# A two-layer graph kernel on one core: the column split of its neighbour lists moves from tiles 26 and 52 to 27 and 54, and the gathers of the last list cover 112 places

## The chip, the cores and the metric

The kernel runs on one core of one Trainium2 chip. The metric is the device time of one execution in microseconds (us), lower is better. The core has five engines with their own instruction streams, TensorE (PE), VectorE (DVE), ScalarE (ACT), GpSimd (POOL) and SyncE (SP), and 16 DMA engines that move data between the device memory and the on-chip memory.

## The reference, cut to what matters

`adj` is a 10000 x 10000 matrix of fp32 in which about two entries of a row besides the diagonal are not zero. It is given dense, so its 400 MB have to be read to find them.

```python
def reference(x, adj, item, W_item, b_item, W_user, b_user, W1):
    h = item @ W_item.T + b_item
    b = x @ W_user.T + b_user
    x = layernorm(x + relu(adj @ h + b))
    d = sum(adj, axis=1) ** -0.5
    A = d[:, None] * adj * d[None, :]
    return layernorm(x + relu(A @ x @ W1))
```

The second layer needs rows of the first layer's result, at the columns where `adj` has entries. So nothing of a row of the second layer that lies at a late column can be summed before the first layer has reached that column.

## The kernel before

**Tiles.** The 10000 rows are cut into 79 tiles of 128 (the last has 16). A program loop over `i` from 0 to 88 works as a pipeline that is written out by hand: in iteration `i` tile `i` is streamed in and scanned, tile `i - 1` is turned into lists of its entries, tile `i - 2` has its entries gathered, tiles `i - 4` to `i - 7` go through the first layer, and the rows of `y` (the first layer's result, multiplied by W1 and scaled) are stored to a scratch tensor in device memory (`y_scratch`).

**Lists.** The entries of a tile that lie off the diagonal are held in `CH = 3` lists, one for each band of columns, of up to 128 places each: place `p` of list `q` holds the column (`jall`), the row (`rall`) and the value (`vall`) of one entry. List 2 holds the first columns, list 1 the middle, list 0 the last; the bands are cut at the tiles in `BT`. A full tile has about 257 entries, some 86 in each list. Places past the end of a list hold an index out of range, and value 0. If any list is longer than it may be (`count_faults`), a flag makes all engines redo the work densely.

**Gathers.** POOL gathers through indirect DMAs, one for each list: `vraw` (the values, one word for each place), `G` (rows of `item`, layer 1) and `Gy` (rows of `y_scratch`, layer 2). Every one of the three kinds has 79 x 3 = 237 issues. One gathered list is multiplied by TensorE with a scatter matrix (`My`, made by DVE in `scatter2`) and so summed into the rows of its tile. Eight buffers `Gy` go around (`GRING`), and a gather waits until the list that used its buffer before has been multiplied.

**Order of the layer-2 lists.** A list may be gathered once all `y` rows of its band are stored (`LAST_TILE`). A planner at the head of the program sets out, for each iteration, which lists are taken early: up to 3 in one iteration (`EARLY`), and up to 4 in the iterations after the last tile has been streamed in (`LATE`), list 2 before list 1, and a tile only 8 iterations after it was streamed in. These stand in `early`, and POOL issues the early gathers of an iteration ahead of the gathers of tile `i - 2`. What is not early by iteration 86 is `rest_of`: the lists are gathered in the order of tiles after the loop, with all lists 0 among them, since list 0 needs the last tile's `y`. A tile's sum is closed there: TensorE adds the rest to what was summed early, ACT applies the relu, DVE and ACT the second layernorm, and SP stores four tiles at a time.

Of the kernel before, what the change touches and what calls it, by code (L numbers as in the profile page):

```python
# [5 lines left out]
P = 128  # L6
# [4 lines left out]
ALU = mybir.AluOpType  # L11
# [7 lines left out]
CH = 3  # L19
RING = 3  # L20
# [4 lines left out]
GRING = 8  # L25
# [7 lines left out]
def gnn_kernel(nc, x, adj, item, W_item, b_item, W_user, b_user, W1, out):  # L33
# [5 lines left out]
    N, D = x.shape  # L39
    assert D == P  # L40
    NT = -(-N // P)
# [11 lines left out]
    XG = -(-NT // XT)  # L53


    BT = (NT // 3, 2 * (NT // 3), NT)
    THR = (BT[1] * P, BT[0] * P, 0)
    LAST_TILE = (NT - 1, BT[1] - 1, BT[0] - 1)
    NS = CH + 1
# [38 lines left out]
    y_dram = nc.dram_tensor("y_scratch", (N, D), F32, kind="Internal").ap()  # L98
    adj_flat = adj.rearrange("a (b o) -> (a b) o", o=1)

    with ExitStack() as ctx:
        def sb(name, shape, dt=F32):
            return ctx.enter_context(nc.sbuf_tensor(name, shape, dt))
# [43 lines left out]
        iota_e = sb("iota_e", [P, P])  # L147
        entry_no = sb("entry_no", [P, CH])
        band_floor = sb("band_floor", [P, CH])
        halves = sb("halves", [P, SLOTS])  # L150
        top = [sb(f"top{b}", [P, SLOTS]) for b in range(2)]
        cidx = sb("cidx", [P, SLOTS], U32)
# [202 lines left out]
        batches = [list(range(b, min(b + OB, NFULL))) for b in range(0, NFULL, OB)] + [[NT - 1]]  # L355
        NSTORED = 16 * len(batches)

        NZERO = 12 + 3 * RING + GRING
        NCONST = 5
        NCST2 = 6  # L360

# [83 lines left out]
        @block.gpsimd  # L445
        def _(pool):
            pool.memset(ident[:, :], 0.0).then_inc(s_zero, 1)
            pool.memset(shift[:, :], 0.0).then_inc(s_zero, 1)
            pool.memset(before[:, :], 1.0).then_inc(s_zero, 1)
            pool.memset(ones_col[:, :], 1.0).then_inc(s_zero, 1)  # L450
            pool.memset(ones_m[:, :], 1.0).then_inc(s_zero, 1)
            pool.memset(eps_col[:, :], EPS).then_inc(s_zero, 1)
            pool.memset(diag[:, NFULL:NT], 1.0).then_inc(s_zero, 1)
            pool.memset(xall[:, NFULL, :], 0.0).then_inc(s_zero, 1)
            pool.memset(rs2[:, :], 1.0).then_inc(s_zero, 1)
            pool.memset(sgn_all[:, NFULL:NT, :], 0.0).then_inc(s_zero, 1)
            pool.memset(ring_step[:, :], RING * P * N).then_inc(s_zero, 1)
            for b in range(RING):
                pool.memset(tile_base[b][:, :], b * P * N).then_inc(s_zero, 1)
                pool.memset(G[b][:, :, :], 0.0).then_inc(s_zero, 1)  # L460
                pool.memset(own[b][:, :], 1.0).then_inc(s_zero, 1)
            for b in range(GRING):
                pool.memset(G2[b][:, :], 0.0).then_inc(s_zero, 1)
            pool.iota(iota_i, [[1, P]], base=0, channel_multiplier=0).then_inc(s_zero, 1)
            pool.wait_ge(s_zero, NZERO)
            pool.affine_select(out=ident[:, :], in_=ident[:, :], compare_op=ALU.not_equal, fill=1.0,
                               base=0, pattern=[[-1, P]], channel_multiplier=1).then_inc(s_const, 1)
            pool.affine_select(out=shift[:, :], in_=shift[:, :], compare_op=ALU.not_equal, fill=1.0,
                               base=1, pattern=[[-1, P]], channel_multiplier=1).then_inc(s_const, 1)
            pool.affine_select(out=before[:, :], in_=before[:, :], compare_op=ALU.is_gt, fill=0.0,  # L470
                               base=0, pattern=[[1, P]], channel_multiplier=-1).then_inc(s_const, 1)
            pool.iota(entry_no[:, :], [[0, CH]], base=0, channel_multiplier=1,
                      allow_small_or_imprecise_dtypes=True).then_inc(s_const, 1)
            pool.iota(row_key[:, :], [[P, NT]], base=1, channel_multiplier=1,
                      allow_small_or_imprecise_dtypes=True).then_inc(s_const, 1)
            pool.wait_ge(s_cst2, NCST2)

            def gather_y(c):
                t, q = order[c]
                known = min((LAST_TILE[q] + 1) * P, N)  # L480
                pool.wait_ge(s_L2, max(c - (GRING - 1), 0))
                pool.indirect_dma_start(G2[c % GRING][:, :], None, y_dram[0:known, :],  # L482
                                        bass.IndirectOffsetOnAxis(ap=jall[:, t * CH + q:t * CH + q + 1], axis=0),
                                        bounds_check=known - 1, oob_is_err=False).then_inc(s_G2[c % GRING], 16)

            seen = -1

            def wait_stored(t):
                for b in range(RING):
                    last = t - (t - b) % RING  # L490
                    if last >= 0:
                        pool.wait_ge(s_yst[b], stored(last))

            for i in range(ITERS):
                for t, q in early[i]:
                    if LAST_TILE[q] > seen:
                        seen = LAST_TILE[q]
                        wait_stored(seen)
                    gather_y(chunk_of[t, q])
                t = i - 2  # L500
                if live(t):
                    r = t % RING
                    pool.wait_ge(s_val, max(t - (RING - 1), 0))
                    pool.wait_ge(s_idx, t + 1)
                    pool.tensor_tensor(vix[r][:, :], rel[r][:, :], tile_base[r][:, :], ALU.add).then_inc(s_vix, 1)  # L505
                    pool.wait_ge(s_vix, 2 * t + 1)
                    pool.wait_ge(s_agg, max(t - (RING - 1), 0))
                    pool.tensor_tensor(tile_base[r][:, :], tile_base[r][:, :], ring_step[:, :],
                                       ALU.add).then_inc(s_vix, 1)
                    for q in range(CH):  # L510
                        pool.indirect_dma_start(vraw[r][:, q:q + 1], None, adj_flat,  # L511
                                                bass.IndirectOffsetOnAxis(ap=vix[r][:, q:q + 1], axis=0)
                                                ).then_inc(s_vg[r], 16)
                    for q in range(CH):
                        pool.indirect_dma_start(G[r][:, q, 0:D], None, item,  # L515
                                                bass.IndirectOffsetOnAxis(ap=jall[:, t * CH + q:t * CH + q + 1], axis=0),
                                                bounds_check=N - 1, oob_is_err=False).then_inc(s_G[r], 16)

            wait_stored(NT - 1)
            for c in range(NEARLY, NT * CH):  # L520
                gather_y(c)

            pool.wait_ge(s_flag, 1)
            faults = pool.value_load(flag[0:1, 0:1], min_val=0, max_val=1 << 20)
            with pool.If(faults == 0):
                pool.wait_ge(s_flag, 1)
            with pool.Else():
                pool.wait_ge(s_ost, NSTORED)
                pool.memset(feat[:, :, D:C], 1.0).then_inc(d_ones, 1)

                def store1(t, k, b, r0):
                    pool.wait_ge(L[0]["tile"][b], k + 1)
                    if r0 is TAIL0:
                        pool.wait_ge(d_x1st[1], 16 * PAIRS)
                        pool.wait_ge(d_yst[1], 16 * PAIRS)
                    pool.dma_start(x1_dram[bass.ds(r0, P), :], x1d[b]).then_inc(d_x1st[b], 16)
                    pool.dma_start(y_dram[bass.ds(r0, P), :], yd[b]).then_inc(d_yst[b], 16)

                tiles(pool, store1)

                def store2(t, k, b, r0):
                    pool.wait_ge(L[1]["tile"][b], k + 1)
                    if r0 is TAIL0:
                        pool.wait_ge(d_ost[1], 16 * PAIRS)
                    pool.dma_start(out[bass.ds(r0, P), :], x1d[b]).then_inc(d_ost[b], 16)

                tiles(pool, store2)
                pool.wait_ge(d_ost[0], 16 * (PAIRS + 1))
                pool.wait_ge(d_ost[1], 16 * PAIRS)
# [344 lines left out]
        def _(dve):  # L894
# [11 lines left out]
            def link(ins):  # L906
                need(mark(ins))
# [5 lines left out]
            nc.vector.memset(cs_all[:, :, 0], 0.0)  # L913
            for q in range(CH):
                nc.vector.memset(band_floor[:, q:q + 1], float(THR[q]))
            for b in range(RING):
                nc.vector.memset(G[b][:, :, D:C], 1.0)
            nc.vector.tensor_copy(iota_e[:, :], iota_i).then_inc(s_cst2, 1)
# [142 lines left out]
            def count_faults():  # L1061
# [15 lines left out]
                totals = bank[2][:, 0:NT * NS].rearrange("p (t s) -> p t s", s=NS)  # L1077
                link(nc.vector.tensor_copy(bad_cap, totals[:, :, 0:CH]))
                link(nc.vector.tensor_tensor(bad_cap, totals[:, :, 1:NS], bad_cap, ALU.subtract))
                link(nc.vector.tensor_scalar(bad_cap, bad_cap, float(P), None, ALU.is_gt))  # L1080
                nc.vector.tensor_reduce(bad[:, 1:2], arena[:, 3 * NT:3 * NT + NT * CH], AX_X, ALU.add)
                nc.vector.memset(bad[:, 2:3], 0.0).then_inc(s_fin, 1)

# [154 lines left out]
```

## Time and profile before

| | |
|---|---|
| median of 3 runs | 1346.96 us (1345.81 to 1349.74) |
| the profiled execution: its own time | 1347.68 us |
| the profiled execution: span from first to last instruction | 1345.9 us |
| busy: PE, DVE, ACT, POOL | 1052.1, 940.6, 874.3, 736.8 us |
| moved by DMA | 442.92 MB |

The span is what the rows of the profile add up to; the time of the execution is 1.8 us longer. A share of busy time is a mean over two very different stages, the streaming of `adj` and what is left after it, so the views below are cut by time.

### The profile page before, as it was taken

The page shows a single profiled execution, that of the slowest core. Times are in us where ns is not written, and L with a number is a line of the kernel's source. Part 1 is how long each engine was busy: PE and PEld are TensorE (multiplying, and loading weights), DVE is VectorE, ACT ScalarE, POOL GpSimd, SP SyncE. Part 2 cuts the span into 40 slices and gives each one's busy share as a digit, 9 for nine tenths or more (in the row PEclk, how much of TensorE's full clock was granted, in tenths as well). Part 3 has the DMA queues.
Part 4 walks back from the last instruction along what each step waited for, and adds up shares of the span by engine and source line. Part 5 has one row for each costly group of instructions (what it writes and reads, how often), then busy time and mean ns, then how long its engine had stood idle before and what let it go on. Part 6 is the DMA issues. An engine that isn't in the chain of part 4 may idle for free.

```text
span 1345.9 us, 20648 instructions
## 1 busy us (share of the span) xinstructions
PE 1052.1 (78%) x4983; PEld 688.5 (51%) x4983; DVE 940.6 (70%) x4978; ACT 874.3 (65%) x1210; POOL 736.8 (55%) x907
## 2 busy tenths in 40 slices
PE   3688788978889978887785888887877777767775
PEld 1345455545555555554553555554554554645553
DVE  2477757656867677786877677687777766666774
ACT  5677677757867777676776777677667766004553
POOL 1335344435443565665564454666657664677775
PEclk9677877777867787887879788689798986666665
DMA  9999999999999999999998999999999992112322
GB/s 376 385 407 409 348 411 406 363 392 407 407 351 409 408 343 405 404 376 344 408 404 325 409 406 371 393 403 403 337 407 400 404 354 49 27 34 60 86 79 55
DMA packets 121583, 442.92 MB, mean 329 GB/s; under 512 B 34722, under 2 KB 75418, under 8 KB 81460
## 3 DMA queue, kind: packets, MB, share of 16 engines
q1 hardware_dynamic: 76180, 410.50, 76.9%
q0 software_dynamic: 22752, 20.79, 5.6%
q10 hardware_dynamic: 22528, 10.25, 2.7%
q8 instruction: 45, 0.74, 0.2%
q14 instruction: 78, 0.64, 0.1%
HBM read 441.66 MB, written 10.24 MB: 336 GB/s over the span
## 4 chain that ended last, share of the span: by engine, by line
DMA 31%; PE 28%; issue 12%; DVE 12%; SPq 9%; ACT 4%; POOL 4%; ACTq 1%; POOLq 0%; DVEq 0%
DMA arena<-in_adj_dram 28%; PE bank L568 13%; SPq L383 5%; ACT signs L773 3%; POOL Gy L482 3%; DMA Gy<-y_scratch,jall 3%; SPq L373 3%; PE bank L596 2%; PE bank L587 2%; PE bank L620 1%; PE bank L640 1%; PE bank L621 1%; PE bank L690 1%; PE bank L614 1%; DVE agg L1018 1%
## 5 line engine op out<-in xcount | busy, mean ns | idle before, releaser
L773 ACT ACTIVATE signs<-arena 128x2500 bf16<-128x2500 f32 (+1 forms) x316 | 721.3, 2283 | 153.8 <-DMA arena<-in_adj_dram 148.7
L568 PE MATMUL bank<-signs,pow 128*128 128x500 bf16 (+1 forms) x1580 | 505.6, 462 | 212.8 <-ACT signs L773 212.1
L568 PEld LDWEIGHTS bank<-signs,pow 128*128 128x128 bf16 (+1 forms) x1580 | 156.6, 112 | 432.3 <-ACT signs L773 254.8
L482 POOL DMA_INDIRECT Gy<-y_scratch,jall x237 | 237.1, 1000 | 73.6 <-issue 66.7
L515 POOL DMA_INDIRECT G<-in_L_gnn_item_feat_dram,jall x237 | 237.6, 1003 | 72.2 <-issue 70.1
L511 POOL DMA_INDIRECT vraw<-in_adj_dram,vix x237 | 227.0, 958 | 74.6 <-issue 71.9
L505 POOL TENSOR_TENSOR vix<-rel,tile_base 128x3 uint32<-128x3 uint32 x79 | 14.8, 188 | 370.6 <-DVE vall L1001 333.0
L1018 DVE SCALAR_TENSOR_TENSOR agg<-own,diag,bank 128x129 f32<-128x129 f32 x79 | 27.5, 348 | 126.6 <-PE bank L596 126.5
L829 ACT ACTIVATE sq<-agg 128x2 f32<-128x2 f32 x79 | 16.0, 202 | 139.2 <-DVE agg L1027 139.2
L933 DVE COPY fields<-bank 128x19 f32<-128x19 f32 x79 | 14.0, 177 | 131.8 <-PE bank L581 131.7
L587 PEld LDWEIGHTS bank<-fields,steps_m 128*128 128x128 f32 x474 | 94.7, 268 | 21.2 <-issue 10.1
L690 PE MATMUL bank<-Gy,My 128*128 128x128 f32 x188 | 62.7, 433 | 32.9 <-DMA Gy<-y_scratch,jall 24.2
L596 PEld LDWEIGHTS bank<-G,M 128*128 128x128 f32 x474 | 80.4, 231 | 15.3 <-issue 5.3
L587 PE MATMUL bank<-fields,steps_m 128*128 128x20 f32 x474 | 83.6, 311 | 2.3 <-DVE steps_m L934 2.3
L1044 DVE TENSOR_SCALAR My<-iota_e,rall,vall 128x128 f32<-128x128 f32 x237 | 74.4, 353 | 12.5 <-PE bank L690 12.2
L596 PE MATMUL bank<-G,M 128*128 128x129 f32 x474 | 79.8, 314 | 0.0
L846 ACT ACTIVATE arena<-bank,scales 128x128 f32<-128x128 f32 x79 | 27.7, 363 | 79.5 <-PE bank L690 79.3
L1006 DVE TENSOR_SCALAR M<-iota_e,rall,vall 128x128 f32<-128x128 f32 x237 | 67.8, 342 | 3.2 <-DVE vall L1001 0.3
L690 PEld LDWEIGHTS bank<-Gy,My 128*128 128x128 f32 x188 | 43.2, 285 | 49.8 <-DVE My L1044 32.8
L792 ACT COPY aggT<-bank 128x128 f32<-128x128 f32 x79 | 20.6, 261 | 69.9 <-PE bank L614 68.4
L942 DVE TENSOR_REDUCE low_all<-bank 128x1 f32<-128x500 f32 x79 | 53.0, 671 | 15.7 <-PE bank L568 15.7
L640 PE MATMUL bank<-Gy,My 128*128 128x128 f32 x286 | 52.5, 318 | 10.1 <-issue 4.6
(150 smaller groups left out, 1946.7 us busy)
## 6 DMA issues: line engine op xcount, KB each, us to landing
arena<-in_adj_dram SPq DMA_DIRECT2D x312, 1250.0 KB, 20.7
own<-in_L_gnn_item_feat_dram ACTq DMA_DIRECT2D x78, 64.0 KB, 8.4
y_scratch<-arena ACTq DMA_DIRECT2D x78, 64.0 KB
out_dram<-arena SPq DMA_DIRECT2D x19, 256.0 KB, 2.4
arena<-in_x_dram SPq DMA_DIRECT2D x9, 512.0 KB, 22.0
vraw<-in_adj_dram,vix POOLq DMA_INDIRECT x237, 5.9
G<-in_L_gnn_item_feat_dram,jall POOLq DMA_INDIRECT x237, 6.1
Gy<-y_scratch,jall POOLq DMA_INDIRECT x237, 3.2
```

The costliest lines, as they stand in the source:

```text
L383: sp.dma_start(xall[:, t0:t1, :], x[t0 * P:t1 * P, :].rearrange("(b p) d -> p b d", p=P)).then_inc(s_x[g % 2], 16)
L482: pool.indirect_dma_start(G2[c % GRING][:, :], None, y_dram[0:known, :], bass.IndirectOffsetOnAxis(ap=jall[:, t * CH + q:t * CH + q + 1], ...
L511: pool.indirect_dma_start(vraw[r][:, q:q + 1], None, adj_flat, bass.IndirectOffsetOnAxis(ap=vix[r][:, q:q + 1], axis=0)).then_inc(s_vg[r], 16)
L515: pool.indirect_dma_start(G[r][:, q, 0:D], None, item, bass.IndirectOffsetOnAxis(ap=jall[:, t * CH + q:t * CH + q + 1], axis=0), bounds_ch ...
L568: last = nc.tensor.matmul(psM[t % 2][:, 0:CW], pow2[0:n, blk, :], src[0:n, j * CW:(j + 1) * CW], start=(blk == 0), stop=(blk == NB - 1))
L587: last = nc.tensor.matmul(psF4[:, q, :], steps_m[:, q, :], fields[t % 2][:, :], start=True, stop=True)
L596: last = nc.tensor.matmul(psG, M[t % 2][:, q, :], G[r][:, q, :], start=(q == 0), stop=(q == CH - 1))
L640: nc.tensor.matmul(psL[n], M2[c % MRING][:, :], G2[c % GRING][:, :], start=True, stop=True).then_inc(s_L2, 1)
L690: nc.tensor.matmul(psL2[t % len(psL2)], M2[c % MRING][:, :], G2[c % GRING][:, :], start=False, stop=(c == last_chunk[t])).then_inc(s_L2, 1)
L773: nc.scalar.activation(signs[k % SIGN_RING][0:n, :], piece[k % ADJ_RING][0:n, :], ACT.Sign, accum_out=sgn_all[0:n, t, p:p + 1]).then_inc(s ...
L1006: last = nc.vector.tensor_scalar(M[t % 2][:, q, :], iota_e[:, :], rall[:, c:c + 1], vall[:, c:c + 1], ALU.is_equal, ALU.mult)
L1044: nc.vector.tensor_scalar(M2[c % MRING][:, :], iota_e[:, :], rall[:, at:at + 1], vall[:, at:at + 1], ALU.is_equal, ALU.mult).then_inc(s_M2, 1)
```

## The change

`BT` becomes (27, 54, 79) instead of (26, 52, 79). The bands of lists 2 and 1 grow from 26 tiles of columns to 27 each, and that of list 0 shrinks from 27 to 25. With that, `LAST_TILE` of list 2 goes from 25 to 26 and that of list 1 from 51 to 53, so the planner can take list 2 from iteration 34 on (33 before) and list 1 from iteration 61 on (59 before). Run with either cut, it takes 139 lists early, 143 before; 98 remain for after the loop, 94 before. All 79 lists 0 are among them, as before, and so are 19 of list 1, 15 before.

A table `PLACES` says how many places the gathers of a list cover: 112 for list 0, 128 for the others. All three kinds of gathers use it, so 3 x 79 = 237 issues of 711 cover 112 places, 16 fewer. The fault count compares each list with its own number of places, for which DVE fills a small table. The buffers `vraw` are set to zero once at the start, since 16 places of them are no longer written.

```diff
-    BT = (NT // 3, 2 * (NT // 3), NT)
+    BT = (27, 54, NT)
+    PLACES = (112, P, P)
     THR = (BT[1] * P, BT[0] * P, 0)
     LAST_TILE = (NT - 1, BT[1] - 1, BT[0] - 1)
...
+        places = sb("places", [P, CH])
...
-        NZERO = 12 + 3 * RING + GRING
+        NZERO = 12 + 4 * RING + GRING
...
                 pool.memset(own[b][:, :], 1.0).then_inc(s_zero, 1)
+                pool.memset(vraw[b][:, :], 0.0).then_inc(s_zero, 1)
...
             def gather_y(c):
                 t, q = order[c]
                 known = min((LAST_TILE[q] + 1) * P, N)
+                n = PLACES[q]
                 pool.wait_ge(s_L2, max(c - (GRING - 1), 0))
-                pool.indirect_dma_start(G2[c % GRING][:, :], None, y_dram[0:known, :],
-                                        bass.IndirectOffsetOnAxis(ap=jall[:, t * CH + q:t * CH + q + 1], axis=0),
+                pool.indirect_dma_start(G2[c % GRING][0:n, :], None, y_dram[0:known, :],
+                                        bass.IndirectOffsetOnAxis(ap=jall[0:n, t * CH + q:t * CH + q + 1], axis=0),
                                         bounds_check=known - 1, oob_is_err=False).then_inc(s_G2[c % GRING], 16)
...
                     for q in range(CH):
-                        pool.indirect_dma_start(vraw[r][:, q:q + 1], None, adj_flat,
-                                                bass.IndirectOffsetOnAxis(ap=vix[r][:, q:q + 1], axis=0)
+                        n = PLACES[q]
+                        pool.indirect_dma_start(vraw[r][0:n, q:q + 1], None, adj_flat,
+                                                bass.IndirectOffsetOnAxis(ap=vix[r][0:n, q:q + 1], axis=0)
                                                 ).then_inc(s_vg[r], 16)
                     for q in range(CH):
-                        pool.indirect_dma_start(G[r][:, q, 0:D], None, item,
-                                                bass.IndirectOffsetOnAxis(ap=jall[:, t * CH + q:t * CH + q + 1], axis=0),
+                        n = PLACES[q]
+                        pool.indirect_dma_start(G[r][0:n, q, 0:D], None, item,
+                                                bass.IndirectOffsetOnAxis(ap=jall[0:n, t * CH + q:t * CH + q + 1], axis=0),
                                                 bounds_check=N - 1, oob_is_err=False).then_inc(s_G[r], 16)
...
                 nc.vector.memset(band_floor[:, q:q + 1], float(THR[q]))
+                nc.vector.memset(places[:, q:q + 1], float(PLACES[q]))
...
-                link(nc.vector.tensor_scalar(bad_cap, bad_cap, float(P), None, ALU.is_gt))
+                link(nc.vector.tensor_tensor(bad_cap, bad_cap, places[:, :].unsqueeze(1).to_broadcast([P, NT, CH]),
+                                             ALU.is_gt))
```

On POOL, where the first early gathers stand, the rows before are these: the two index additions of tile 30, its three value gathers and three row gathers, then the early gathers of iteration 33, then tile 31 and the next early ones (the shape is places x elements of a place).

```order
L505 TENSOR_TENSOR vix<-rel,tile_base 128x3
L508 TENSOR_TENSOR tile_base<-tile_base,ring_step 128x3
L511 DMA vraw<-in_adj_dram,vix 128x1 x3
L515 DMA G<-in_L_gnn_item_feat_dram,jall 128x128 x3
L482 DMA Gy<-y_scratch,jall 128x128 x3
L505 TENSOR_TENSOR vix<-rel,tile_base 128x3
L508 TENSOR_TENSOR tile_base<-tile_base,ring_step 128x3
L511 DMA vraw<-in_adj_dram,vix 128x1 x3
L515 DMA G<-in_L_gnn_item_feat_dram,jall 128x128 x3
L482 DMA Gy<-y_scratch,jall 128x128 x3
```

With the change the first early gathers on POOL stand behind tile 31, in iteration 34:

```order
L509 TENSOR_TENSOR vix<-rel,tile_base 128x3
L512 TENSOR_TENSOR tile_base<-tile_base,ring_step 128x3
L516 DMA vraw<-in_adj_dram,vix 112x1
L516 DMA vraw<-in_adj_dram,vix 128x1 x2
L521 DMA G<-in_L_gnn_item_feat_dram,jall 112x128
L521 DMA G<-in_L_gnn_item_feat_dram,jall 128x128 x2
L486 DMA Gy<-y_scratch,jall 128x128 x3
```

The early gathers moved one tile later, and the first of the three gathers of each kind in a tile covers 112 places.

At the end of POOL's program, from the early gathers of iteration 80 on, these rows stand before: tile 78, the last, and behind it all the remaining layer-2 gathers, 24 early ones of iterations 81 to 86 and 94 of the rest.

```order
L482 DMA Gy<-y_scratch,jall 128x128 x4
L505 TENSOR_TENSOR vix<-rel,tile_base 128x3
L508 TENSOR_TENSOR tile_base<-tile_base,ring_step 128x3
L511 DMA vraw<-in_adj_dram,vix 128x1 x3
L515 DMA G<-in_L_gnn_item_feat_dram,jall 128x128 x3
L482 DMA Gy<-y_scratch,jall 128x128 x118
```

With the change the same place on POOL reads so; behind the last row here, a gather of 128 places and one of 112 take turns 18 times more.

```order
L509 TENSOR_TENSOR vix<-rel,tile_base 128x3
L512 TENSOR_TENSOR tile_base<-tile_base,ring_step 128x3
L516 DMA vraw<-in_adj_dram,vix 112x1
L516 DMA vraw<-in_adj_dram,vix 128x1 x2
L521 DMA G<-in_L_gnn_item_feat_dram,jall 112x128
L521 DMA G<-in_L_gnn_item_feat_dram,jall 128x128 x2
L486 DMA Gy<-y_scratch,jall 128x128 x24
L486 DMA Gy<-y_scratch,jall 112x128 x60
L486 DMA Gy<-y_scratch,jall 128x128
L486 DMA Gy<-y_scratch,jall 112x128
```

So 118 gathers behind the last tile became 24 + 60 + 2 x 19 = 122, of which 79 cover 112 places.

## Rows read from the trace of the kernel before

**Rows 1.** The page, 40 slices of the span: DMA busy in tenths, and GB/s

```profile
DMA  9999999999999999999998999999999992112322
GB/s 376 385 407 409 348 411 406 363 392 407 407 351 409 408 343 405 404 376 344 408 404 325 409 406 371 393 403 403 337 407 400 404 354 49 27 34 60 86 79 55
```

**Rows 2.** Busy time by stretch: PE, PEld, DVE, ACT, POOL, clock, DMA

```profile
1159.30:1172.76 13.46, 10.75 (x50) 8.66 (x50) 10.96 (x51) 1.77 (x9) 10.31 (x13) 0.62 0.13 30
1172.76:1216.80 44.04, 26.24 (x110) 19.22 (x110) 23.77 (x101) 2.63 (x13) 33.77 (x36) 0.64 0.13 32
1216.80:1335.20 118.40, 85.86 (x340) 69.20 (x340) 84.75 (x360) 57.64 (x167) 90.97 (x91) 0.62 0.28 74
1335.20:1345.90 10.70, 1.92 (x8) 1.35 (x7) 2.23 (x12) 4.16 (x12) 0.00 (x0) 0.50 0.15 44
```

**Rows 3.** POOL's instructions in order of time: start, duration, what, idle before

```profile
1159.30 0.18 POOL L505 TENSOR_TENSOR vix<-rel,tile_base 128x3 uint32<-128x3 uint32 x1 [3.34 <-DVE vall L1001]
1159.56 0.19 POOL L508 TENSOR_TENSOR tile_base<-tile_base,ring_step 128x3 uint32<-128x3 uint32 x1
1160.06 0.98 POOL L511 DMA_INDIRECT vraw<-in_adj_dram,vix  x1 [0.31 <-issue]
1161.34 0.95 POOL L511 DMA_INDIRECT vraw<-in_adj_dram,vix  x1 [0.31 <-issue]
...
1181.13 1.00 POOL L482 DMA_INDIRECT Gy<-y_scratch,jall  x1 [0.30 <-issue]
1182.43 1.00 POOL L482 DMA_INDIRECT Gy<-y_scratch,jall  x1 [0.30 <-issue]
...
1334.18 1.00 POOL L482 DMA_INDIRECT Gy<-y_scratch,jall  x1 [0.31 <-issue]
```

**Rows 4.** POOL's groups of 1159.3 to 1335.2 us: count, busy, mean ns, idle before

```profile
L482 POOL DMA_INDIRECT Gy<-y_scratch,jall x122 | 122.4, 1003 | 37.2 <-issue 32.0 <-PE bank L690 4.0 <-PE bank L640 1.2
L515 POOL DMA_INDIRECT G<-in_L_gnn_item_feat_dram,jall x6 | 6.1, 1016 | 1.8 <-issue 1.8
L511 POOL DMA_INDIRECT vraw<-in_adj_dram,vix x6 | 5.7, 956 | 1.7 <-issue 1.5
```

**Rows 5.** All gathers of each kind: duration in ns as minimum/median/maximum

```profile
L482 POOL DMA_INDIRECT Gy<-y_scratch,jall x237: 992/997/1099, 472.4 to 1334.2; - x119
L515 POOL DMA_INDIRECT G<-in_L_gnn_item_feat_dram,jall x237: 992/1001/1103, 48.6 to 1179.8; - x119
L511 POOL DMA_INDIRECT vraw<-in_adj_dram,vix x237: 940/950/1125, 44.7 to 1176.0; - x119
```

**Rows 6.** Groups of PE, then of DVE, 1214 to 1290 us

```profile
L690 PE MATMUL bank<-Gy,My 128*128 128x128 f32 x116 | 36.7, 413 | 19.0 <-DMA Gy<-y_scratch,jall 12.9 <-DVE My L1044 5.4
L686 PE MATMUL bank<-arena,ident 128*128 128x128 f32 x117 | 33.1, 379 | 1.0 <-DVE arena L1059 1.0
...
L1044 DVE TENSOR_SCALAR My<-iota_e,rall,vall 128x128 f32<-128x128 f32 x59 | 20.7, 354 | 0.0
L1137 DVE TENSOR_TENSOR arena<-arena 128x128 f32<-128x128 f32 x56 | 16.3, 291 | 11.5 <-ACT arena L846 11.4
```

**Rows 7.** The chain that ended last, its final steps: start, duration, what

```profile
1334.18 2.41 DMA Gy<-y_scratch,jall
1336.59 0.14 issue
1336.72 0.78 PE bank L690 x2
...
1340.61 1.25 ACT arena L840 x3
```

**Rows 8.** Queue of POOL's gathers: packets, MB, share of 16 engines

```profile
q0 software_dynamic: 22752, 20.79, 5.6%
```

**Rows 9.** Program start, then fault count near 1204 us, by time

```profile
1.96 0.09 POOL L459 MEMSET tile_base<- 128x3 uint32 x1
6.64 0.06 DVE L915 MEMSET band_floor<- 128x1 f32 x3
16.70 0.69 PE L556 MATMUL bank<-ident,arena 128*128 128x128 f32 x2 [16.70 <-DMA bias<-in_L_gnn_b_user_dram]
...
1203.55 0.41 DVE L1079 TENSOR_TENSOR arena<-bank,arena 128x237 f32<-128x237 f32 x1
1203.99 0.39 DVE L1080 TENSOR_SCALAR arena<-arena 128x237 f32<-128x237 f32 x1
```

## Prediction, made before the changed kernel had run

> **What bounds the kernel now.** I first read the 40 slices of the span, because a share of busy time over the whole span mixes stages. The DMA engines are full for the first 33 slices, and then nearly idle [rows 1]: a slice is 1345.9 / 40 = 33.6 us, so the stream of the adjacency matrix ends near 33 x 33.6 = 1110 us, and some 235 us follow in which DMA is not the limit. The change does nothing to the 400 MB of the stream, so the question is what holds those last 235 us.
>
> For that I took the busy time by stretches, and then POOL's own order of time. From 1172.76 us to 1335.2 us POOL is busy for 77% of each stretch and no other engine is busier, PE and DVE about 72% in the longer one [rows 2]. 77% does not look like a bound. POOL's rows show why it is one: a gather takes 1.00 us, the next starts 0.30 us later, and that gap carries the name of no waiting partner in most rows; it stands behind an index addition of 0.19 us in the same size (0.31 us) as behind a gather of 1.00 us [rows 3]. So 1.30 us is the least step from one gather to the next, and POOL never falls out of it: the 118 layer-2 gathers behind the last tile start from 1181.13 to 1334.18 us, which is 153.05 / 117 = 1.308 us apart [rows 3]. The last time POOL waits for work of somebody else is at 1159.30 us (3.34 us, for DVE) [rows 3]. From there to 1335.18 us it issues 122 + 6 + 6 = 134 gathers, and of the idle time in front of its layer-2 gathers 32.0 us of 37.2 are "issue", the rest gaps of the same 0.30 us [rows 4]. Behind the last gather come its landing, its product and the last norms and stores, to 1345.9 us [rows 7]. **The end of the kernel is therefore the number of gathers that POOL issues after 1159.30 us times the step of each.** Both change.
>
> **The change, part by part.**
>
> *Four more gathers in the bound stretch.* The bands of lists 2 and 1 close one and two iterations later, and the planner takes 139 lists early instead of 143. The planner's last iterations are full (4 lists each) with either cut, so the four are missing from the stream, where POOL has room, and stand among the rest: 122 gathers behind the last tile instead of 118. Each adds a step: 4 x 1.308 = **+5.2 us**. Nothing hides this, because in this stretch POOL has no idle time but the fixed gap. What the four leave in the stream (three gathers an iteration for some iterations, one for others) was hidden there under a full DMA, and gives nothing back. The rows that are moved are the same: 107 early lists before iteration 79 of 89.3 entries each against 111 of 86.1, counted from the same draw that the reference makes.
>
> *Gathers of 112 places.* In the bound stretch these are all 79 layer-2 gathers of list 0, and the two `vraw` and two `G` gathers of list 0 of tiles 77 and 78, which stand behind 1159.30 us: 83 gathers. What one saves, call it s, is the unknown, since every gather of the trace has 128 places. Bounds: the gap of 0.30 us is fixed, so at most the busy time scales with the places, 16/128 x 1003 ns [rows 4] = 125 ns, and s lies between 0 and 125 ns. I exclude a loss: 112 is 16 x 7, so the work still spreads over 16 queues, and every gather already makes the same packets however many of its places are filled (22752 / 711 = 32 packets each [rows 8]). Then 83 x s lies between 0 and 10.4 us. Which end is nearer? By the reference's draw the lists of full tiles hold 57 to 115 entries and those of the last tile 12 to 15, and yet 237 gathers lie at 992 to 997 ns from minimum to median [rows 5], so the price does not follow the filled places; a padded place costs as much as a filled one, or places cost little. The only pair of rows in which the work for a place differs is `vraw` against `G`: a word without a bounds check takes 950 ns, a 512 B row with one 1001 ns [rows 5]. An extra test and a longer row for each of 128 places is worth 51 ns, 0.4 ns a place, while s = 125 ns would need 7.8 ns for each place and nothing fixed in a gather. That speaks for the lower half. I take a third of the upper bound, s = 42 ns: 83 x 0.042 = **-3.5 us**. The break-even is s = 5.2 / 83 = 63 ns, half of the upper bound.
>
> The Trainium skill, page "DMA: Bandwidth & Descriptors", section "Anatomy of one DMA — SWDGE (gpsimd) path", calls the making of descriptors a small, variable part of a DMA's fixed price, of which many can be emitted before the added cost shows. That speaks against the change: by it s is near 0 and the sum is the first term alone; by the rows it stays open between 0 and 125 ns.
>
> *Can another engine take over?* Where a tile has one list left, PE idles 19.0 us in front of its list products and 1.0 us in front of the others, of 76 us [rows 6]: about 56 us of work for 56 tiles, 1.0 us a tile. DVE idles 11.5 us in front of its sum alone [rows 6], at most 64.5 / 56 = 1.15 us a tile. The step with all of s would be 1.308 - 0.125 = 1.18 us, still above both. So a shorter gather is not given back, only the cushion shrinks.
>
> *Stream.* The 158 `vraw` and `G` gathers of list 0 carry 16 places less. POOL's queue holds the DMA engines for 5.6% of the span [rows 8], 75 us for 711 gathers, 106 ns each; one eighth of that for 158 gathers is at most 2.1 us. What falls away is padding, not rows, so I take 0 and keep -2.1 us as the end.
>
> *Small edits.* Three POOL and three DVE memsets at the start, 0.09 and 0.06 us each and overlapped [rows 9], lie under the 16.70 us for which PE waits for a DMA; without that cover they would cost under 0.3 us. The fault count compares with a second tensor instead of a number: 0.41 against 0.39 us by the neighbouring rows [rows 9], on DVE, while POOL sets the step; uncovered, 0.02 us. Both count nothing.
>
> *Sum.* 5.2 - 3.5 = +1.7 us. On the profiled execution that is 1347.68 + 1.7 = 1349.4 us. The median of the runs is 0.72 us lower, so I forecast 1346.96 + 1.7 = **1348.7 us**, +0.13%.
>
> **The rivals.** A measurement of this kernel can tell about 0.3%, 4.0 us, from no change.
>
> *Slower: a gather has one price whatever its places.* Place: the same 83 gathers. s is 0, the four added steps stand alone, 1346.96 + 5.2 = 1352.2 us, +0.39%. It decides from s below 14 ns (5.2 - 83 s > 4.0). For it: the constant 997 ns, and the little that separates `vraw` from `G` [rows 5]. Against it: both facts are of gathers with 128 places, and a loop over 128 places is constant too. Chance 0.30. (By the rule of the page cited above this is what happens; the trace does not contradict it.)
>
> *Faster: places are all of the price.* s = 125 ns: 5.2 - 10.4 = -5.2 us, 1341.8 us, -0.39%. It needs s above 111 ns, or above 86 ns if the stream also gives its 2.1 us. For it: padded and filled places cost the same, as in a loop over places [rows 5]. Against it: an instruction without any fixed part. Chance 0.20.
>
> *The lists don't fit.* Then the flag sends everything down the dense path, which reads the 400 MB twice more, over 2 x 1000 us. Counted from the reference's draw, the longest list 0 has 106 entries of 112 and the longest others 116 of 128. Chance 0.
>
> **How the numbers follow.** Forecast (s between 14 and 111 ns, -4.0 to +4.0 us): 0.50. Slower 0.30, faster 0.20. The range goes from the full price of places, 1341.8, to the constant price with the runs' own scatter of about 1 us, 1353; the stream's 2.1 us below that is left out.
>
> **What would show it.** The step between layer-2 gathers of 112 places, at 128 still 1.30 us: 1.26 us by my sum, 1.30 by the slower rival, 1.18 by the faster. The gap of 0.30 us unchanged. 122 gathers behind the last tile, and no wait of POOL longer than the gap among them. DMA full until the same time near 1110 us. I would be wrong if the gather with 7 places for each of 16 queues were dearer than with 8, if the stream ended elsewhere by more than 2 us, or if PE or DVE began to hold POOL back through the eight buffers.

## The result, and the profile after

The changed kernel takes 1349.22 us (median of 20 runs) against 1346.16 us for the kernel before (20 runs): ratio 1.0022, 95% interval 1.0015 to 1.0029, so 3.0 us longer (2.0 to 3.9). The forecast was 1348.7 us, 1.7 us longer than the median of the first three runs, in a range from 1341.8 to 1353 us. The time is as forecast; the parts are not, as the experiments show.

The page of the changed kernel, DMA busy in tenths and GB/s in 40 slices of its span of 1350.3 us:

```profile
DMA  9999999999999999999998999999999991012321
GB/s 375 387 405 407 346 409 404 357 393 402 410 345 407 408 351 405 404 375 370 408 407 318 410 401 370 397 402 406 342 404 406 405 311 33 24 41 62 86 68 55
```

The picture is that of [rows 1]: a full DMA for 33 slices, then a long stretch without it. POOL's instructions of the changed kernel in order of time (start, duration, what, idle before), where the bound stretch begins, at the first gather behind the last tile, where the gathers of list 0 begin to take turns with those of list 1, and at the last gather:

```profile
1159.01 0.19 POOL L509 TENSOR_TENSOR vix<-rel,tile_base 128x3 uint32<-128x3 uint32 x1 [4.88 <-DVE vall L1008]
...
1180.86 1.00 POOL L486 DMA_INDIRECT Gy<-y_scratch,jall  x1 [0.30 <-issue]
...
1287.32 0.99 POOL L486 DMA_INDIRECT Gy<-y_scratch,jall  x1 [0.30 <-issue]
1288.62 0.98 POOL L486 DMA_INDIRECT Gy<-y_scratch,jall  x1 [0.30 <-issue]
1289.90 1.02 POOL L486 DMA_INDIRECT Gy<-y_scratch,jall  x1 [0.30 <-issue]
...
1338.59 0.99 POOL L486 DMA_INDIRECT Gy<-y_scratch,jall  x1 [0.30 <-issue]
```

These rows answer to [rows 3]. The stretch begins at the same time as before (1159.01 against 1159.30 us), and the gathers behind the last tile now take 1338.59 - 1180.86 = 157.73 us instead of 153.05: 122 gathers, a step of 157.73 / 121 = 1.304 us instead of 1.308. A gather of 112 places is 0.98 to 0.99 us long, one of 128 is 1.00, and the gap of 0.30 us stands. The step has barely moved, and the count has won. Within the stretch the median step is 1.30 us among the 24 gathers of 128 places, 1.29 us among the 60 of 112 places behind them, and where the sizes take turns the mean is 1.316 us.

POOL's group of the layer-2 gathers in that stretch of the changed kernel, and behind it the durations in ns (minimum/median/maximum) of all 237 layer-2 gathers, which answer to [rows 4, 5]:

```profile
L486 POOL DMA_INDIRECT Gy<-y_scratch,jall x126 | 125.8, 999 | 38.4 <-issue 33.5 <-PE bank L696 3.0 <-PE bank L646 1.8
```

```profile
L486 POOL DMA_INDIRECT Gy<-y_scratch,jall x237: 984/997/1122, 488.3 to 1338.6; - x119
```

A third of the gathers have an eighth less places, and the mean went from 1003 to 999 ns, the minimum from 992 to 984 ns. POOL still waits for nobody in there: the idle time is "issue", and the rest are gaps of the usual 0.30 us under another name.

### The profile page after: what moved, and what is told of

Same layout as the page of the kernel before. It is cut to its first block, busy times and chain, and to the rows that moved or that the text cites. A ratio compares the mean times of both kernels' runs of the same rounds, so it can differ in the third digit from the quotient of the medians.

```text
span 1350.3 us, 20646 instructions
## 1 busy us (share of the span) xinstructions
PE 1046.9 (78%) x4983; PEld 684.2 (51%) x4983; DVE 940.5 (70%) x4977; ACT 876.6 (65%) x1210; POOL 736.4 (55%) x910
## 4 chain that ended last, share of the span: by engine, by line
DMA 47%; PE 21%; issue 11%; DVE 8%; SPq 6%; ACT 4%; POOL 3%; ACTq 0%; POOLq 0%; DVEq 0%
DMA arena<-in_adj_dram 44%; PE bank L574 9%; ACT signs L779 3%; SPq L385 3%; DMA Gy<-y_scratch,jall 3%; SPq L375 2%; POOL Gy L486 2%; PE bank L602 2%; PE bank L593 2%; PE bank L646 1%; PE bank L696 1%; PE bank L626 1%; PE bank L627 1%; PE bank L620 1%; DMA bias<-in_L_gnn_b_user_dram 1%
## 5 line engine op out<-in xcount | busy, mean ns | idle before, releaser
L696 PE MATMUL bank<-Gy,My 128*128 128x128 f32 x196 | 67.7, 445 | 32.0 <-DMA Gy<-y_scratch,jall 25.6
L602 PEld LDWEIGHTS bank<-G,M 128*128 128x128 f32 x474 | 77.4, 224 | 14.4 <-issue 5.0
L646 PE MATMUL bank<-Gy,My 128*128 128x128 f32 x278 | 51.2, 318 | 11.5 <-issue 5.8
```

The costliest lines, as they stand in the source:

```text
L602: last = nc.tensor.matmul(psG, M[t % 2][:, q, :], G[r][:, q, :], start=(q == 0), stop=(q == CH - 1))
L646: nc.tensor.matmul(psL[n], M2[c % MRING][:, :], G2[c % GRING][:, :], start=True, stop=True).then_inc(s_L2, 1)
L696: nc.tensor.matmul(psL2[t % len(psL2)], M2[c % MRING][:, :], G2[c % GRING][:, :], start=False, stop=(c == last_chunk[t])).then_inc(s_L2, 1)
```

## The experiments

Ratios are against the kernel before, measured in the same session, with 95% intervals. "Behind the last tile" stands for the layer-2 gathers behind the last row gather; their extent is from the start of the first to the start of the last in each profile. "Last scan" is where the last sign scan of the stream stands on ACT, by the start of its closing row. The change itself was run a second time. The sessions ran on different chips, with the kernel before on each: e1 to e4, e5 to e7, e8 to e11, and e12 by itself. e3 has a single run (1346.34 us) and is read for its gathers alone, so it isn't in the table. The diffs of e2, e8 and e12 are against the changed kernel, those of e10 and e11 against e8, all others against the kernel before.

| kernel | median, us | ratio (interval) | us by the ratio | gathers behind the last tile, extent in us | last scan, us |
|---|---|---|---|---|---|
| before | 1346.16 to 1347.68 | 1 | 0 | 118, 153.05 | 1141.27 |
| the change | 1349.22 | 1.0022 (1.0015 to 1.0029) | +3.0 | 122, 157.73 | 1140.07 |
| e9: the change again | 1348.82 | 1.0017 (1.0008 to 1.0026) | +2.3 | 122, 157.68 | 1138.90 |
| e1: cut alone | 1351.26 | 1.0029 (1.0019 to 1.0039) | +3.9 | 122, 158.54 | 1138.66 |
| e4: cut the other way | 1342.94 | 0.9963 (0.9950 to 0.9976) | -5.0 | 114, 148.39 | 1140.76 |
| e2: 112 places, both layers | 1345.79 | 0.9982 (0.9972 to 0.9992) | -2.4 | 118, 152.78 | 1140.35 |
| e8: the same again | 1344.61 | 0.9993 (0.9984 to 1.0003) | -0.9 | 118, 152.66 | 1138.37 |
| e10: 112 places, layer 2 only | 1338.42 | 0.9946 (0.9932 to 0.9959) | -7.3 | 118, 152.21 | 1134.75 |
| e11: 112 places, layer 1 only | 1344.57 | 0.9987 (0.9978 to 0.9996) | -1.8 | 118, 153.38 | 1139.10 |
| e12: small edits alone | 1339.98 | 0.9952 (0.9938 to 0.9965) | -6.5 | 118, 153.55 | 1133.78 |
| e5: layer-1 padding out | 1348.13 | 1.0007 (0.9997 to 1.0017) | +0.9 | 118, 153.34 | 1143.11 |
| e7: 4 early | 1324.64 | 0.9833 (0.9819 to 0.9847) | -22.5 | 98, 126.68 | 1144.77 |
| e6: 4 early, cut 25 and 50 | 1319.25 | 0.9793 (0.9778 to 0.9807) | -27.9 | 92, 119.05 | 1145.70 |

**e1, the cut alone.**

```diff
-    BT = (NT // 3, 2 * (NT // 3), NT)
+    BT = (27, 54, NT)
```

> The kernel before with the cut at tiles 27 and 54 alone, all gathers at 128 places. Theory A (the time is the number of gathers behind the last tile times a step of 1.30 us; 16 places less give almost nothing): four added steps, +5.2 us against before, and some 0.7 us above the changed kernel. Rival B (the smaller gathers give about 2 us back in the stream, through less padding in the DMA queues): +5.2 us against before, and 2 to 3 us above the changed kernel. Rival C (the later early gathers themselves shorten the stream): +3 to +4 us against before. All see 122 gathers behind the last tile.

Behind the last tile 122 gathers stand in 158.54 us, 5.5 us more than the 118 of before: four steps of 1.31 us and the scatter of the steps. POOL's first and last gather there:

```profile
1178.42 0.99 POOL L482 DMA_INDIRECT Gy<-y_scratch,jall  x1 [0.30 <-issue]
...
1336.96 1.00 POOL L482 DMA_INDIRECT Gy<-y_scratch,jall  x1 [0.30 <-issue]
```

The whole kernel is 3.9 us longer (2.6 to 5.3) by the runs. That is less than the stretch grew; in this profile the first gather starts 2.7 us before that of [rows 3]. The count term is there at its price. Against rival B, e1 is 0.9 us above the changed kernel and 1.6 us above e9 and not 2 to 3, but the intervals are too wide to rule that out; e5 goes after it. Rival C (the later early gathers shorten the stream) fits the 3.9 us as well, and the last scan ends 2.6 us earlier than before; two executions of one kernel, e2 and e8, differ by 2.0 us there, so e1 doesn't settle it.

**e4, the cut the other way**, at tiles 25 and 50.

```diff
-    BT = (NT // 3, 2 * (NT // 3), NT)
+    BT = (25, 50, NT)
```

> The kernel before with the cut the other way, at tiles 25 and 50, all gathers at 128 places: the planner takes 147 lists early, 90 remain after the loop. Theory A: four steps fewer behind the last tile, -5.2 us against before (1341 us, ratio 0.996). Rival C (where the early gathers lie changes the stream): -3 to -4 us. Rival D (what ends the kernel is not POOL's count of gathers but the products and norms of 79 tiles): 0 us.

114 gathers in 148.39 us, 4.7 us less, and the kernel 5.0 us shorter (3.2 to 6.7). The count of gathers behind the last tile sets the end in both directions, so rival D is out; rival C's -3 to -4 us lies within the interval, but the last scan is not later than before, as a mirror image of e1 would have it. The change moved the cut to the wrong side.

**e3, the price of a gather by its places.**

```diff
+            def scan_of(t, q):
+                if q > 0:
+                    return P
+                if t < 64:
+                    return (128, 112, 96, 64, 32, 16, 128)[t // 10]
+                return (128, 64, 16)[(t - 64) // 5]
...
+                n = scan_of(t, q)
-                pool.indirect_dma_start(G2[c % GRING][:, :], None, y_dram[0:known, :],
+                pool.indirect_dma_start(G2[c % GRING][0:n, :], None, y_dram[0:known, :],
...
```

> The kernel before, with the layer-2 gathers of list 0 at 128, 112, 96, 64, 32 and 16 places for ten tiles each, then five pairs each with list 1 at 128 and list 0 at 128, 64 and 16. Entries beyond the places of a list are left out of the second layer. Theory A (a nearly fixed price, about 9 ns for 16 places): durations of 997, 988, 979, 961, 943 and 934 ns, and a gap of 0.30 us at all sizes; a gather of 128 places behind a smaller one costs some 20 ns more. The prediction's third of the upper bound: 997, 955, 913, 829, 745, 703 ns. Full price of places: 997, 872, 748, 498, 249, 125 ns.

POOL's instructions in order of time, one of each size of 128, 112, 96, 64, 32 and 16 places, then three gathers, of 128, 64 and 128 places, where these two sizes take turns:

```profile
1212.09 1.00 POOL L490 DMA_INDIRECT Gy<-y_scratch,jall  x1 [0.30 <-issue]
...
1234.25 0.98 POOL L490 DMA_INDIRECT Gy<-y_scratch,jall  x1 [0.30 <-issue]
...
1248.25 0.95 POOL L490 DMA_INDIRECT Gy<-y_scratch,jall  x1 [0.30 <-issue]
...
1258.38 0.94 POOL L490 DMA_INDIRECT Gy<-y_scratch,jall  x1 [0.30 <-issue]
...
1270.80 0.90 POOL L490 DMA_INDIRECT Gy<-y_scratch,jall  x1 [0.30 <-issue]
...
1285.18 0.88 POOL L490 DMA_INDIRECT Gy<-y_scratch,jall  x1 [0.30 <-issue]
...
1313.45 1.06 POOL L490 DMA_INDIRECT Gy<-y_scratch,jall  x1 [0.30 <-issue]
1314.82 0.94 POOL L490 DMA_INDIRECT Gy<-y_scratch,jall  x1 [0.30 <-issue]
1316.06 1.11 POOL L490 DMA_INDIRECT Gy<-y_scratch,jall  x1 [0.30 <-issue]
```

From 128 to 16 places the gather falls from 1.00 to 0.88 us: 0.12 / 112 = 1.1 ns a place, 17 ns for 16 places, and some 0.86 us that no place pays for. The gap stays at 0.30 us. My 42 ns was too much by a factor of 2.5, theory A's 9 ns too little by half. The Trainium skill, page "DMA: Bandwidth & Descriptors", section "Anatomy of one DMA — SWDGE (gpsimd) path", has many descriptors emitted before the added cost shows; the trace agrees in that seven eighths of the places weigh 12% of the gather. A gather of 128 places behind a smaller one is dearer, 1.06 and 1.11 us here (1.01 to 1.11 us over all pairs of this run) and 1.02 us in the changed kernel where sizes take turns, so a part of the 17 ns is lost at each change of size.

**e2 and e8, the places alone**, with the cut of before: `PLACES = (112, P, P)`, and the fault limit left at 128.

```diff
-    BT = (27, 54, NT)
+    BT = (NT // 3, 2 * (NT // 3), NT)
     PLACES = (112, P, P)
...
-                nc.vector.memset(places[:, q:q + 1], float(PLACES[q]))
+                nc.vector.memset(places[:, q:q + 1], float(P))
```

> The kernel before with its cut at tiles 26 and 52, and the gathers of list 0 at 112 places alone. One list of the reference's draw has 113 entries there; the fault limit is left at 128, so one entry of one row is left out of both layers. Theory A: the 118 gathers behind the last tile shorten by about 9 ns each for the 79 of list 0 less what a change of size from gather to gather costs, so -0.5 to 0 us against before. Rival B (the stream gains from less padding): -2 to -3 us. My prediction's own term (42 ns for each of 83 gathers): -3.5 us, with steps of 1.26 us.

> Cut at tiles 26 and 52, list 0 gathered at 112 places in both layers, a second time (one list has 113 entries; one entry is left out). Theory A (only the steps of POOL behind the last tile count): 79 gathers at 9 ns less, less what the changes of size cost, -0.7 to 0 us against before. Rival F (the smaller gathers give some 2 us back ahead of that stretch): -2 to -3 us, as in the first run of this kernel.

The stretch behind the last tile shrank by 0.27 and 0.39 us, as theory A has it. The kernels were 2.4 us (1.1 to 3.8) and 0.9 us (-0.4 to 2.2) shorter. e2 lies where rival B has it; e8, the same kernel again, lies near theory A and is not clear of no change. What goes beyond the stretch lies ahead of the last tile: their last scans end 0.9 and 2.9 us before that of before, and these are two executions of one kernel, so a single profile places the last scan to some 2 us. That something else moves the stream was the open point, and e5 and e10 to e12 went after it.

**e5, does the stream feel the padding?**

```diff
...
+                pool.memset(vraw[b][:, :], 0.0).then_inc(s_zero, 1)
...
-                        pool.indirect_dma_start(vraw[r][:, q:q + 1], None, adj_flat,
-                                                bass.IndirectOffsetOnAxis(ap=vix[r][:, q:q + 1], axis=0)
+                        pool.indirect_dma_start(vraw[r][0:16, q:q + 1], None, adj_flat,
+                                                bass.IndirectOffsetOnAxis(ap=vix[r][0:16, q:q + 1], axis=0)
...
-                        pool.indirect_dma_start(G[r][:, q, 0:D], None, item,
+                        pool.indirect_dma_start(G[r][0:96, q, 0:D], None, item,
...
```

> The kernel before with nearly all padding taken out of the two first-layer gathers: the value gathers of all lists cover 16 places, the row gathers 96 (values behind place 16 are taken as zero, rows behind 96 are left out). That takes away 79 x (3 x 112 + 3 x 32) = 34,128 places, 13 times the 2 x 79 x 16 = 2,528 that the change takes out of these gathers. Theory A (the stream doesn't feel the padding; only POOL's count of gathers and their nearly fixed price end the kernel): six value gathers in the bound stretch at 0.11 us less and six row gathers at 0.03 us less, so 0 to -1 us. Rival B (about 2 us of the stream hang on the change's 2,528 places): up to 13 x 2 = -26 us, and at least several us.

0.9 us longer (-0.4 to +2.3) with 13 times the places gone. Rival B is out: nothing like its -26 us, and the stream doesn't get shorter with less padding.

**e9 to e12, the change taken apart.** e9 is the changed kernel again. e10 and e11 are e8 with 128 places again in the first layer (e10) or in the second (e11):

```diff
 e10, at the two gathers of the first layer
-                        n = PLACES[q]
+                        n = P
 e11, in gather_y
-                n = PLACES[q]
+                n = P
```

and e12 keeps only the small edits, the table, its memsets and those of `vraw`, and the other comparison:

```diff
-    BT = (27, 54, NT)
-    PLACES = (112, P, P)
+    BT = (NT // 3, 2 * (NT // 3), NT)
+    PLACES = (P, P, P)
```

> The changed kernel itself, on the same chip as its parts. Theory A: +4.3 to +5 us against before. Rival F: +2.5 to +3.5 us.

> Cut at tiles 26 and 52, only the layer-2 gathers of list 0 at 112 places (one entry of one row is left out of the second layer). Theory A: -0.7 to 0 us against before. Rival F, if what is given back lies in the first layer's gathers: the same -0.7 to 0 us; if it lies in the second layer's: -2 to -3 us.

> Cut at tiles 26 and 52, only the value and row gathers of list 0 at 112 places (one entry of one row is left out of the first layer, and its value of the second). Theory A: 0 us against before (four of these gathers lie in the bound stretch, 0.04 us). Rival F, if what is given back lies in the first layer's gathers: -1.5 to -2.5 us.

> The change's small edits alone: the cut at tiles 26 and 52 and 128 places everywhere, but with the table of places, its three memsets on DVE, the three memsets of the value buffers on POOL, and the fault count against the table. The order of all gathers and their sizes are those of before, and the 12 bytes of the table for each partition move every tile that is laid out behind it. Theory A with small edits at nothing: 0 us against before. Rival G (the some 2 us that every kernel with these edits gave back ahead of the last tile, and none without them, come from the small edits): -1.5 to -3 us, with the last sign scan of the stream 1 to 3 us earlier than before's and the step behind the last tile unchanged at 1.308 us. Rival H (the stream's length differs from build to build by some us for no reason in the gathers): any value from -3 to +3 us, with the step unchanged.

e9 gives +2.3 us (1.1 to 3.5) and so repeats the change. e11's -1.8 us (0.5 to 3.0 shorter) lies where rival F puts it if the first layer's gathers give something back, but e10's -7.3 us (5.5 to 9.2 shorter) lies beyond all that was expected, and so does e12, by which the first layer's smaller gathers can't be what e11 gains from. e12 is the surprise: with the gathers of before in the order and size of before, it is 6.5 us shorter (4.7 to 8.4). Its step behind the last tile is that of before (153.55 / 117 = 1.312 us), so the gain lies in the stream. The last sign scan on ACT, of the kernel before, of e12, and of e11, in order of time:

```profile
1141.27 0.18 ACT L773 ACTIVATION_READ_ACCUMULATOR signs<-arena 16x1 f32 x1
```

```profile
1133.78 0.19 ACT L779 ACTIVATION_READ_ACCUMULATOR signs<-arena 16x1 f32 x1
```

```profile
1139.10 0.18 ACT L779 ACTIVATION_READ_ACCUMULATOR signs<-arena 16x1 f32 x1
```

The stream of e12 ends 7.5 us earlier than that of before; e11, which adds only the first layer's gathers of 112 places to e12, ends 5.3 us later than e12. The same shows in what DMA moved from 50 to 1100 us (the busy times of PE, PEld, DVE, ACT, POOL, then the granted clock, the DMA share and GB/s), in the kernel before, in e12 and then in e11:

```profile
50.00:1100.00 1050.00, 857.38 (x4202) 548.31 (x4202) 766.56 (x4147) 751.99 (x947) 561.64 (x690) 0.80 0.99 389
```

```profile
50.00:1100.00 1050.00, 844.58 (x4224) 540.38 (x4225) 771.72 (x4179) 757.75 (x953) 567.24 (x695) 0.82 0.99 391
```

```profile
50.00:1100.00 1050.00, 857.71 (x4207) 547.90 (x4207) 767.45 (x4160) 755.14 (x950) 565.09 (x691) 0.80 0.99 389
```

391 against 389 GB/s is half a per cent of 1050 us, some 5 us, at the same busy share of the DMA engines. The gain doesn't arise where the memsets stand: POOL's first index addition starts at 43.78 us in e12 and 43.72 us before, the last scan of tile 47 stands at 684.90 us in e12 and 685.15 us before, that of tile 63 at 911.93 and 915.31 us, and the distance grows to 7.5 us at the end. TensorE's granted clock doesn't tell the builds apart either: it is 0.82 against 0.80 in the stretch shown, but over all runs its median is 0.78 in the kernel before, e10, e11 and e12.

Taken as parts: small edits -6.5 us (e12); the second layer's 112 places -0.8 us (e10 less e12); the first layer's 112 places +4.7 us (e11 less e12); the cut +3.9 us (e1). They sum to +1.3 us, against +3.0 and +2.3 us measured for the whole, each part with an interval of 1 to 3 us. The runs give the two sizes a second time, in one session: the first layer's 112 places +6.4 us (e8 less e10), the second layer's +0.9 us (e8 less e11), which is no change within the intervals; and the cut +3.2 us (e9 less e8). e10 and e12, with all first-layer gathers at 128 places, are short; the change, e2, e8, e9 and e11, with a third of them at 112, are not.

**e6 and e7, a version that beats both.** The planner may take 4 early lists in an iteration instead of 3, with the cut of before (e7) or at 25 and 50 (e6):

```diff
-EARLY = 3
+EARLY = 4
...
 e6 only
-    BT = (NT // 3, 2 * (NT // 3), NT)
+    BT = (25, 50, NT)
```

> The kernel before with up to 4 early lists in an iteration instead of 3, the cut at tiles 26 and 52 as before, all gathers at 128 places: 158 lists early, 98 gathers behind the last tile instead of 118. Theory A: 20 steps of 1.31 us, -26 us, 1320 us. Rival D: the gain is smaller than the count, with waits of POOL on PE or of PE on DVE behind the last tile. Rival E: the stream becomes longer.

> The cut at tiles 25 and 50 and up to 4 early lists in an iteration instead of 3, all gathers at 128 places: 158 lists early, and 92 layer-2 gathers behind the last tile instead of 118. Theory A (count times step): 26 steps of 1.31 us and two more of iteration 80, -34 to -37 us, 1310 us. Rival D (the products and norms of 79 tiles, about 1.0 us each for PE and 1.15 us for DVE, take over behind the last tile): some of it lost, -20 to -30 us. Rival E (the fourth list in an iteration makes the stream longer, through POOL or DVE): the stretch begins later than 1159 us, and the gain shrinks by as much.

The first and the last gather behind the last tile, in e6:

```profile
1187.33 0.99 POOL L482 DMA_INDIRECT Gy<-y_scratch,jall  x1 [0.30 <-issue]
...
1306.38 0.99 POOL L482 DMA_INDIRECT Gy<-y_scratch,jall  x1 [0.30 <-issue]
```

92 gathers in 119.05 us: the step is still 119.05 / 91 = 1.308 us, so PE and DVE have not taken over (rival D is out) and the stretch is 34.0 us shorter. It starts 6.2 us later, though, as rival E has it: the last scan of the stream ends at 1145.70 us, 4.4 us later than before. That the fourth early list does this is not shown, since e12's stream differs from that of before by more with the same early lists. What is left is 27.9 us, 1319.25 us in all, ratio 0.9793 (0.9778 to 0.9807). e7 shows the same with 26.4 us won and 3.8 us given back. The small edits of e12 were not tried on top.

## Why the prediction was right, and where its parts were not

- **What bounds the kernel: right.** POOL's count of gathers after the stream, times a step: the extent behind the last tile follows it from 92 to 122 gathers with a step of 1.30 to 1.31 us in all kernels with 128 places (before, e1, e4, e6, e7).
- **Four more gathers, +5.2 us: right.** e1's stretch grew by 5.5 us and e9's is 5.0 us longer than e8's; e4 gives the mirror image. The whole kernel grew by 3.9 us (2.6 to 5.3) in e1.
- **Gathers of 112 places, -3.5 us: the size was off.** s, what a gather of 112 places saves, is 17 ns by the scan (e3), not 42, and the change of sizes takes some back: 79 gathers gave 0.3 to 1.3 us behind the last tile (e2, e8 and e10 against the four kernels with 118 gathers of 128 places, 153.05 to 153.55 us), the change's own stretch 0.8 us against e1 (158.54 to 157.73). The bounds of 0 and 125 ns held it, and the row that pulled me to the lower half, 51 ns between `vraw` and `G`, should have pulled further. The nearly constant price that I gave to the slower rival is what the gathers show: 0.8 us over 79 is 10 ns each, below the 14 ns from which that rival was to decide, and behind the last tile the change lost 4.7 of its 5.2 us.
- **"I exclude a loss" of smaller gathers, and the stream's -2.1 to 0 us: wrong.** A gather of 112 places is not dearer itself, but the builds in which the first layer's gathers of list 0 cover 112 places are longer, by 4.7 us (e11 against e12) and 6.4 us (e8 against e10), and by their last scans (5.3 and 3.6 us) most of it lies in the stream; less padding gives nothing in e5.
- **Small edits at nothing: wrong.** The build that has them alone is 6.5 us shorter (e12). I priced their instructions, which are as cheap as I said (0.06 us by POOL's first index addition), and not what else they move.
- **The sum, +1.7 us: near the +3.0 us measured by luck, because two errors cancel.** +5.5 us for the count and -0.8 us for the places make +4.7 us behind the last tile, 3.0 us above my sum; the medians leave some 1.7 us that must have been given back elsewhere, where I had put 0. By the parts this is the difference of -6.5 and +4.7 us that I did not foresee. The profiles place it only roughly: the first gather behind the last tile starts 0.3 us earlier than before in the changed kernel's profile, which is of an execution 2.7 us above the median, and 1.9 us earlier in e9's. The last scans end 1.2 and 2.4 us earlier; my own sign of being wrong was 2 us.

**What stays open.** That the stream's length depends on these edits is shown by two short builds (e10, e12) and by five runs of three others with the table (the change and e9, e2 and e8, e11), and the two kernels that ran twice came out alike within their intervals; the mechanism is not. The small edits add a table of 12 bytes in each partition ahead of most tiles, which would shift their addresses, and six memsets at the start; these were not run apart. e5 has the memsets of `vraw` without the table and is not short, but its first-layer gathers are smaller too. Nor is it shown why a third of the first-layer gathers at 112 places costs the stream some 5 us; POOL has room there. It may also be that the length of the stream differs by several us from build to build for reasons that have nothing to do with the gathers, and that the grouping above is chance; a build with the table alone, and one with the same bytes unused, would tell.

## What to carry to other kernels

Count what the bounding queue issues before making each issue smaller: an indirect DMA here cost 0.86 us plus 1.1 ns for each place, and 0.30 us of gap, so one gather fewer is worth as much as 16 places less in some 75 gathers. When one cut trades count against size, try the cut in both directions. And when a sum comes out right, run its parts: here the build with the edits thought free alone was 6.5 us shorter, more than the 3.0 us by which the change was longer.

## What was not expected of the hardware

- The price of an indirect DMA on POOL is 1.00, 0.98, 0.95, 0.94, 0.90 and 0.88 us for 128, 112, 96, 64, 32 and 16 places, and one of 128 places right behind a smaller one (112, 64 or 16) mostly takes 1.01 to 1.11 us.
- With the same gathers and a DMA busy share of 0.99, the stream of 400 MB ended 7.5 us earlier (1133.78 against 1141.27 us) in a build that adds 12 bytes of table in each partition and a few memsets at the start; the runs are 6.5 us shorter (4.7 to 8.4), and why stays open.
